# Embedding pooling and three residual blocks: quartered weight pieces, interleaved copies, and five lent rows per sample in one unit

**Profiler page.** The page is one execution under the profiler, slowest core; times in us unless marked ns, Lnnn a source line. Parts: engine busy times, 40 slices in busy tenths (PEclk is TensorE's granted clock), DMA queues, the critical chain, the costliest instruction groups (busy, mean ns, idle before and its releaser), DMA issues.

```text
span 4145.0 us, 60722 instructions
## 1 busy us (share of the span) xinstructions
PE 1986.3 (48%) x9803; PEld 1695.0 (41%) x9803; DVE 810.9 (20%) x1356; ACT 33.4 (1%) x89; POOL 3020.2 (73%) x3206
## 2 busy tenths in 40 slices
PE   0000199302982049710697008950099401997729
PEld 0000087202861048610585007830088201886629
DVE  0010122201222113221122112220122211232301
ACT  0000000000000000000000000000000000000001
POOL 7777777777777777777777777777777777777740
PEclk9999999656996579855898558975599755998869
DMA  2222144331534324342343423434143431546535
GB/s 65 59 64 60 28 131 108 110 96 30 159 80 124 81 62 142 79 130 60 94 112 101 125 41 96 126 98 125 29 130 92 126 96 28 172 121 223 161 131 182
DMA packets 266992, 422.12 MB, mean 102 GB/s; under 512 B 94323, under 2 KB 124356, under 8 KB 266564
## 3 DMA queue, kind: packets, MB, share of 16 engines
q1 hardware_dynamic: 143456, 310.55, 23.0%
q0 software_dynamic: 102400, 105.06, 11.4%
q10 hardware_dynamic: 20708, 2.24, 2.3%
HBM read 417.57 MB, written 0.01 MB: 101 GB/s over the span
## 4 chain that ended last, share of the span: by engine, by line
POOL 45%; PE 19%; issue 17%; SPq 13%; DMA 4%; DVE 1%; POOLq 0%; ACT 0%; DVEq 0%
POOL rows L206 43%; PE sums L394 12%; SPq L525 10%; PE first_sum L364 7%; DMA rows<-in_emb_table,idx_b 2%; POOL shared L206 2%; SPq L174 2%; DMA weights<-in_w 1%; DVE pooled L260 1%; DMA rows<-in_emb_table,idx_a 0%; PE turned L347 0%; DMA shared<-in_emb_table,idx_b 0%; SPq L503 0%; DMA shared<-in_emb_table 0%; POOLq L229 0%
## 5 line engine op out<-in xcount | busy, mean ns | idle before, releaser
L206 POOL DMA_INDIRECT rows<-in_emb_table,idx_a x1792 | 1691.0, 944 | 549.2 <-issue 546.5
L206 POOL DMA_INDIRECT rows<-in_emb_table,idx_b x1280 | 1207.6, 943 | 390.6 <-issue 384.8
L364 PE MATMUL first_sum<-feat,weights 128*128 128x256 f32 (+1 forms) x1872 | 402.8, 373 | 1820.0 <-DVE feat L272 1756.5
L364 PEld LDWEIGHTS first_sum<-feat,weights 128*128 128x128 f32 x1872 | 336.8, 202 | 1863.5 <-issue 1818.9
L394 PE MATMUL sums<-hidden,weights 128*128 128x256 f32 (+1 forms) x4680 | 960.2, 366 | 159.2 <-DMA weights<-in_w 159.2
L394 PEld LDWEIGHTS sums<-hidden,weights 128*128 128x128 f32 x4680 | 824.8, 195 | 295.3 <-issue 198.9
L260 DVE TENSOR_REDUCE pooled<-rows 128x64 f32<-128x512 f32 x384 | 385.4, 1014 | 1519.9 <-DMA rows<-in_emb_table,idx_b 1240.3
L394 PE MATMUL sums<-feat,weights 128*128 128x256 f32 (+1 forms) x2808 | 563.1, 364 | 42.3 <-DMA weights<-in_w 42.3
L394 PEld LDWEIGHTS sums<-feat,weights 128*128 128x128 f32 x2808 | 497.8, 196 | 105.1 <-issue 45.0
L282 DVE SCALAR_TENSOR_TENSOR sums<-sums,vecs,feat 128x256 f32<-128x256 f32 (+1 forms) x351 | 162.6, 463 | 824.6 <-PE sums L394 817.6
L206 POOL DMA_INDIRECT shared<-in_emb_table,idx_b x128 | 120.8, 944 | 39.0 <-issue 39.0
(11 more groups left out here) (17 smaller groups left out, 20.4 us busy)
## 6 DMA issues: line engine op xcount, KB each, us to landing
shared<-in_emb_table SPq DMA_DIRECT2D x8192, 0.2 KB
shared<-in_emb_table ACTq DMA_DIRECT2D x8192, 0.2 KB
weights<-in_w SPq DMA_DIRECT2D x27, 3584.0 KB
weights<-in_w SPq DMA_DIRECT2D x27, 3072.0 KB
weights<-in_w SPq DMA_DIRECT2D x18, 3328.0 KB
weights<-in_w SPq DMA_DIRECT2D x18, 1664.0 KB
rows<-in_emb_table,idx_a POOLq DMA_INDIRECT x1792
rows<-in_emb_table,idx_b POOLq DMA_INDIRECT x1280
```

The costliest lines, as they stand in the source:

```text
L206: return pool.indirect_dma_start(out=to[:, at * DIM:(at + 1) * DIM], out_offset=None, in_=table, in_offset=bass.IndirectOffsetOnAxis(ap=id ...
L364: last = nc.tensor.matmul(first_sum[:, m, 0:N], block_of(j, k, m), feat[:, k, 0:N], start=(k == 0 and m % PER_BANK == 0), stop=(k == CHUNK ...
```

**Timings so far.**

| what | before |
|---|---|
| timed, median of 3 (lowest to highest) | 4148.62 us (4146.34 to 4150.23) |
| the profiled execution's own time | 4146.84 us |
| its span | 4145.0 us |
| GpSimd busy | 3020.2 us (73%), 3206 instructions |
| TensorE matmul busy | 1986.3 us (48%), mean granted clock 0.797 |
| VectorE busy | 810.9 us (20%) |
| ScalarE busy | 33.4 us (1%) |
| mean busy share of the 16 DMA engines, from 0 to 3500 us | 0.27 to 0.36 |
| the same, from 3500 to 4145 us | 0.50 |
| moved by DMA | 422.12 MB, mean 102 GB/s |

**Task.**

```python
pooled = emb_table[x].sum(axis=2)              # x: 2048 x 26 x 8
feat = pooled.reshape(x.shape[0], -1)          # 2048 x 1664
for w1, b1, w2, b2 in blocks:                  # hidden widths 1024, 1024, 512
    h = relu(feat @ w1 + b1)
    feat = relu(h @ w2 + b2 + feat)
return sigmoid(feat @ lin_w + lin_b)
```

**Change tried.** Three parts. First, each of the 12 weight pieces is issued as four DMAs, each a quarter of the piece's row blocks, and spread over the batches of lent rows, so that SP issues at most one part after a batch in a wide pass; TensorE waits for all four parts of a piece. Second, VectorE no longer pools all chunks and then copies all of them: it copies chunk k - 1 right after it has pooled chunk k. Third, in the first unit of each wide pass five rows per sample and field are lent instead of four, so that GpSimd gathers three there; the second unit and the narrow passes keep four. SP and ScalarE now read the row addresses once per band and unit, 20 or 16 at a time in wide passes instead of 32. The lent indices of all passes lie in one tile per field, as before, with bands of different lengths for wide and narrow passes.

```diff
@@ -33,7 +33,8 @@
-    LENT = (4, 4)
+    LENT = {2: ((5, 5), (4, 4)), 1: ((4, 4),)}
     LAST = CHUNKS - 1
     OWN = FIELDS - FPC
     SLOTS = 12
@@ -45,6 +46,23 @@
     ROW_BYTES = DIM * 4
     ROW_SHIFT = ROW_BYTES.bit_length() - 1
     assert OWN % SLOTS == 0 and ROW_BYTES == 1 << ROW_SHIFT
+    def lent(p_units, u, f):
+        return LENT[p_units][u][f]
+    ALL_PASSES = [(p * WIDE, WIDE) for p in range(WIDE_PASSES)] + [
+        (WIDE_PASSES * WIDE + p, 1) for p in range(NARROW_PASSES)]
+    BAND_OF_PASS = {(units, f): QUARTERS * sum(lent(units, u, f) for u in range(units))
+                    for units in (WIDE, 1) for f in range(FPC)}
+    def band_start(p, units, f):
+        wide, narrow = BAND_OF_PASS[WIDE, f], BAND_OF_PASS[1, f]
+        return p * wide if units == WIDE else p * narrow + WIDE_PASSES * (wide - narrow)
+    BAND_ALL = [band_start(PASSES, 1, f) for f in range(FPC)]
     matrices = [w for pair in zip(w1s, w2s) for w in pair]
@@ -56,6 +74,8 @@
         PIECES += ([(i, 0, r_cut, 0, cs), (i, r_cut, rs, 0, cs)] if i == 0 else
                    [(i, 0, rs, 0, c_cut), (i, 0, rs, c_cut, cs)])
     PIECE_COUNT = len(PIECES)
+    PARTS = 4
     assert PIECE_COUNT % WSLOTS == 0
     WSIZE = max((r1 - r0) * (c1 - c0) * P for _, r0, r1, c0, c1 in PIECES)
...
@@ -167,12 +187,11 @@
         table_bytes = table.bitcast(U8).rearrange("v b -> (v b)")
-        def rows_at(engine, f, p, units, q):
-            each = QUARTERS * LENT[f]
-            start = units_before(p, units) * each
+        def rows_at(engine, f, p, units, u, q):
+            start = band_start(p, units, f) + QUARTERS * sum(lent(units, v, f) for v in range(u))
             _, vals = nc.values_load_multi_w_load_instructions(
-                lent_at[f][q:q + 1, bass.ds(start, units * each)], engines=[engine],
+                lent_at[f][q:q + 1, bass.ds(start, QUARTERS * lent(units, u, f))], engines=[engine],
                 min_val=0, max_val=(VOCAB - 1) * ROW_BYTES,
                 skip_runtime_bounds_check_because="every index names a row of the table")
             return vals
@@ -184,13 +203,21 @@
         def row_of(at):
             return table_bytes[bass.ds(at, ROW_BYTES)].rearrange("(a c) -> a c", a=1)
-        def lent_source(f, u0, u1):
-            return r_x[u0 * P:u1 * P, FIELDS - FPC + f, 0:LENT[f]].rearrange("(w q) b -> q w b", q=BANDS)
-        def lent_place(f, u0, u1):
-            each = QUARTERS * LENT[f]
-            return lent_idx[f][:, u0 * each:u1 * each].rearrange("q (w b) -> q w b", b=LENT[f])
+        def lent_source(p, u, f):
+            first, units = ALL_PASSES[p]
+            n = first + u
+            return r_x[n * P:(n + 1) * P, FIELDS - FPC + f, 0:lent(units, u, f)].rearrange(
+                "(j q) b -> q j b", q=BANDS)
+        def lent_place(p, u, f):
+            _, units = ALL_PASSES[p]
+            each = lent(units, u, f)
+            start = band_start(p, units, f) + QUARTERS * sum(lent(units, v, f) for v in range(u))
+            return lent_idx[f][:, start:start + QUARTERS * each].rearrange("q (j b) -> q j b", b=each)
+        LENT_LOADS = [sum(units * FPC for _, units in some) for some in (ALL_PASSES[:1], ALL_PASSES[1:])]
         block = ctx.enter_context(nc.Block())
@@ -219,7 +246,7 @@
                         pool.wait_ge(fields_pooled, BASE + fields_before(p, units))
                         pool.sem_inc(fields_begun, 1)
-                        for b in range(LENT[f], BAG):
+                        for b in range(lent(units, u, f), BAG):
                             column(shared[:, u, f, :], b, idx, u, col + b).then_inc(pool_landed[u][f], 16)
                     else:
@@ -240,6 +267,13 @@
         def _(dve):
             dve.sem_inc(fields_pooled, BASE)
+            def landed_by(p, units, of, u, f):
+                wide, narrow = of(lent(WIDE, u, f)), of(lent(1, 0, f))
+                if units == WIDE:
+                    return (p + 1) * wide
+                return (p + 1) * narrow + WIDE_PASSES * (wide - narrow)
             def pool_fields(p, units, start, end):
                 for n in range(start, end):
                     g, u, f = field_order(units)[n]
@@ -247,11 +281,10 @@
                         dve.wait_ge(chunks_turned, p * CHUNKS + (g + 1))
                     if g == LAST:
-                        if LENT[f] < BAG:
-                            dve.wait_ge(pool_landed[u][f], (p + 1) * ((BAG - LENT[f]) * 16))
-                        for q in range(QUARTERS):
-                            lent_landed = (sp_landed, act_landed)[f][u][q]
-                            dve.wait_ge(lent_landed, (p + 1) * (LENT[f] * BANDS * 16))
+                        dve.wait_ge(pool_landed[u][f], landed_by(p, units, lambda n: BAG - n, u, f) * 16)
+                        for j in range(QUARTERS):
+                            dve.wait_ge((sp_landed, act_landed)[f][u][j],
+                                        landed_by(p, units, lambda n: n, u, f) * (BANDS * 16))
                         source = shared[:, u, f, :]
                     else:
                         dve.wait_ge(rows_landed[n % SLOTS],
@@ -265,11 +298,14 @@
             def one_pass(p, units, early, after, after_units):
                 helped = after is None
-                pool_fields(p, units, early, units * FIELDS)
                 N = units * P
-                for k in range(0 if helped else CHUNKS):
-                    dve.wait_ge(chunks_turned, p * CHUNKS + (CHUNKS + k + 1))
-                    nc.vector.tensor_copy(feat[:, k, 0:N], turned[:, k % 2, 0:N]).then_inc(feat_copied, 1)
+                for k in range(CHUNKS + 1):
+                    pool_fields(p, units, max(early, k * units * FPC), min(k + 1, CHUNKS) * units * FPC)
+                    if k and not helped:
+                        dve.wait_ge(chunks_turned, p * CHUNKS + (CHUNKS + k))
+                        nc.vector.tensor_copy(feat[:, k - 1, 0:N],
+                                              turned[:, (k - 1) % 2, 0:N]).then_inc(feat_copied, 1)
                 blocks = done = 0
                 for i in range(2 * BLOCKS):
                     blk, down = i // 2, i % 2
...
@@ -339,7 +376,8 @@
             pe.wait_ge(vecs_ready, 1)
             def piece_landed(p, j):
-                pe.wait_ge(weight_landed[j % WSLOTS], p * (PIECE_COUNT // WSLOTS * 16) + (j // WSLOTS + 1) * 16)
+                pe.wait_ge(weight_landed[j % WSLOTS],
+                           p * (PIECE_COUNT // WSLOTS * PARTS * 16) + (j // WSLOTS + 1) * PARTS * 16)
             def turn(p, units, k):
                 pe.wait_ge(fields_pooled, fields_before(p, units) + (BASE + (k + 1) * units * FPC))
...
@@ -436,9 +476,9 @@
                 act.wait_ge(fields_pooled, BASE + fields_before(p, units))
                 act.sem_inc(act_fetch_begun, 1)
-                for q in range(BANDS):
-                    at = rows_at(ACT_ENGINE, 1, p, units, q)
-                    for n, (u, j, b) in enumerate(product(range(units), range(QUARTERS), range(LENT[1]))):
+                for q, u in product(range(BANDS), range(units)):
+                    at = rows_at(ACT_ENGINE, 1, p, units, u, q)
+                    for n, (j, b) in enumerate(product(range(QUARTERS), range(lent(units, u, 1)))):
                         act.dma_start(lent_home(u, 1, j, q, b), row_of(at[n])).then_inc(act_landed[u][j], 16)
             def finish(p, units):
@@ -497,11 +537,13 @@
                 sp.dma_start(tile[:, 0:units, :],
                              src.rearrange("(u s) c -> s u c", s=P)).then_inc(done, 16)
-            def load_piece(j):
+            def load_part(j, part):
                 i, r0, r1, c0, c1 = PIECES[j]
-                to = weights[:, j % WSLOTS, 0:(r1 - r0) * (c1 - c0) * P]
-                sp.dma_start(to.rearrange("p (k c) -> p k c", k=r1 - r0),
-                             matrices[i].rearrange("(k p) c -> p k c", p=P)[:, r0:r1, c0 * P:c1 * P]
+                a, z = (r0 + (r1 - r0) * n // PARTS for n in (part, part + 1))
+                width = (c1 - c0) * P
+                to = weights[:, j % WSLOTS, (a - r0) * width:(z - r0) * width]
+                sp.dma_start(to.rearrange("p (k c) -> p k c", k=z - a),
+                             matrices[i].rearrange("(k p) c -> p k c", p=P)[:, a:z, c0 * P:c1 * P]
                              ).then_inc(weight_landed[j % WSLOTS], 16)
             def piece_used(p, j):
@@ -513,36 +555,38 @@
                 else:
                     sp.wait_ge(hidden_summed, p * HID + (HID0[i // 2] + c1))
-            def next_piece(p, j, more):
-                if j + WSLOTS < PIECE_COUNT or more:
+            def next_part(p, j, part):
+                if part == 0:
                     piece_used(p, j)
-                    load_piece((j + WSLOTS) % PIECE_COUNT)
-            def fetch(p, units, q):
-                at = rows_at(SP_ENGINE, 0, p, units, q)
```

(61 more changed lines are left out.)

**Predicted.** SP's queue was to bound six wide passes (503 to 504 us, 510 with 7 us of stalls kept), above GpSimd's 497. The sum was 4149 - 3 + 60 - 37 = 4169 us, range 4100 to 4235.

**Effect.** The kernel now needs 2.8% more time.

The changed kernel takes 4262.8 us (median of 4, 4261.3 to 4266.4) against 4148.4 us before: 1.0276 times the time, interval 1.026 to 1.0293, 114 us slower. The forecast was 4169 us with a range up to 4235.

The account below looks back on a forecast made before the run.

Parts of the forecast that it names:

- GpSimd's pace and what two gathers less could give: Wide passes: 400 gathers at 1.25 us each; two fewer in each of seven passes give 497.2 us a pass, 17.5 us in all.
- SP becomes the limit: Wide passes: a band of 20 and 16 rows costs SP 14.8 us, 32 bands 474 us instead of 409, above GpSimd's 497 in total.
- Quartering and copies take away stalls: SP's wide-pass stage: most of some 65 us of stalls and waits behind large pieces go; 36 added weight issues cost 16 us.
- the forecast with 7 us of stalls kept: SP's stage in a wide pass: 510 us if 7 us of stalls stay, against 503 to 504 us with none.
- From SP's last issue to the last pooled field: End of a wide pass: 4 us until the last field is pooled, added to SP's stage of 4 + 474 + 22 us.
- the 17 us between SP's last issue and the release of the shared tile: End of a wide pass before the change: SP's stage ends at 2487 us, then waits until 2504 us, read as slack.
- The sum itself: Whole kernel: 4149 - 3 + 60 - 37 = 4169 us, with about 60 us added by six wide passes and a first one.
- The first pass: First wide pass: bound by GpSimd, not by SP, with -3 us in the sum.
- The narrow passes: Both narrow passes end on SP; fewer stalls bring them toward GpSimd's 250 us, giving back some 35 us, -37 in the sum.

**Why the prediction was wrong.**

The main cause of the outcome, 114 us slower, is the fifth lent row in the first unit of wide passes. With four rows everywhere and all else as changed, the kernel took 4124.2 us, 23 us less than before; with five, 4262.8 us. The fifth row turns the wide passes from GpSimd's 499.5 us into passes of 519.8 us that SP sets. The prediction had the direction right and the size wrong: it forecast 20 us more.

**GpSimd's pace and what two gathers less could give: right, but beside the point.** The prediction counted 1.25 us a gather and 17.5 us in all. GpSimd spared 14 gathers, left the chain of waits, and spent 150 us waiting for free slots instead of 9.

**SP becomes the limit: right.** The prediction took a straight line through bands of 32 and 16 rows and got 14.8 us for one of 20 and 16; the trace has 14.7, against 12.8 before. Over 32 bands that is 62 us more in a stage that was issuing for 477 of 500 us.

**Quartering and copies take away stalls: right.** 12 whole pieces cost SP 62 us a pass beyond the rows. 48 parts cost 33 us, 22 of them issuing, and most of the rest one wait of about 10 us for TensorE. Each half of this was shown alone, with the five rows in place. With whole pieces in the changed kernel it took 4335 us, and SP needed up to 35.9 us for 72 row issues that take 28 us unhindered. With the copies put back behind all poolings it took 4353 us, and SP waited 143 us in total for TensorE to be done with pieces of the first matrix, against 5. Up to SP's last issue the forecast with 7 us of stalls kept was 507 us from the pass's start; the six passes after the first have 502.8 to 508.6, mean 506.3.

**From SP's last issue to the last pooled field: the step that failed most.** The prediction put 4 us there. Measured in these six passes are 12 to 16 us, mean 13.5: 10.0 to 14.1 until the last rows land, then VectorE's sums. That is 9.5 us in each of six passes, 57 of the 94 us by which the sum was short. The allowance fits the last narrow pass, where no other engine was fetching at the end. The lag hangs on ScalarE: with its last four bands left out and SP's work untouched, the rows landed 1.2 to 1.6 us after their issue and the kernel took 4193 us; with the fifth row at SP alone they landed after 1.3 to 1.7 us, 4188 us. In both ScalarE had stopped 51 us or more before SP; in the changed kernel it stops 2 to 12 us before.

The fifth row did not create this lag; it moved the end of the stage into it. Each one-row fetch is one packet of 256 bytes in the trace (9088 of each on SP's queue and on ScalarE's). Matched in order with SP's issues, the packets of one wide pass of the changed kernel begin 8 to 16 us after their issue from 100 us into the pass for as long as ScalarE fetches too, mean 10. In the kernel before they begin 8 to 23 us after it, mean 12, and yet 0.9 us after it at the end, since ScalarE had stopped 65 us earlier. So the 17 us between SP's last issue and the release of the shared tile, which the prediction read as slack, were slack in that kernel; what it missed is that ScalarE's fifth row moves ScalarE's end too.

**The sum itself: 9 us lost.** By its own terms a pass was 4 + 474 + 22 + 7 + 4 = 511 us, and six of them 69 us over 499.5; the prediction took 60. With the first pass (23 us) and the narrow passes (14 us) below, and 4 us given back by stages a little shorter than 507 us, the misses come to 99 us; the spans of the profiled executions differ by 118.6 us where the timed medians differ by 114.

**The first pass: a missed wait.** The prediction held that GpSimd would set it, and its sum has -3 us for it, against 505.8 us before. It takes 525.7, and the chain in it is ScalarE's queue. These are its issues at the start of the kernel before, and then of the changed one (timeline: start, duration, issues):

```profile
0.73 2.90 ACTq L428 DMA_DIRECT2D lent_idx<-in_r_x  x4
...
9.85 50.13 ACTq L442 DMA_DIRECT2D shared<-in_emb_table  x128
```

```profile
0.73 15.80 ACTq L467 DMA_DIRECT2D lent_idx<-in_r_x  x32
...
21.65 37.06 ACTq L482 DMA_DIRECT2D shared<-in_emb_table  x92
```

The index loads were made one for each pass, unit and field, 32 of them in place of 4, so ScalarE fetches its first row 12 us later, and with five rows its issuing lasts 493 us against 416. Its last row is issued at 514.5 us and lands 10 us later (chain of waits):

```profile
514.55 9.97 DMA shared<-in_emb_table
```

The prediction had examined only SP's queue. This term is 23 us of the miss. The late start alone costs nothing: with four rows everywhere and the same 32 loads the first pass took 505.9 us. With the fifth row at ScalarE alone it took 519.8 us, with the fifth row at SP alone 505.0.

**The narrow passes: right in kind, too large in size.** 37 us were in the sum, 23 came. The first fell from 269.0 to 252.7 us, close to GpSimd's pace; the second only from 266.5 to 259.4, since SP still sets its end.

**The costs do not add.** Against four rows everywhere, the fifth row costs 7 us at ScalarE alone, 64 at SP alone, and 139 at both. SP alone makes its stage too long; ScalarE's fifth row is nearly free while SP has time left, and makes SP's rows land later once SP is the last. The prediction summed SP's queue by itself.

What in the hardware couples the two streams is not settled by these runs. The Trainium skill, page "DMA: Bandwidth & Descriptors", section "Issuing engines are not separate DMA queues", says that DMAs issued by SP, ScalarE and GpSimd run on the same 16 DMA engines and interleave; by that the streams can hold each other up, and the trace agrees, as SP's rows land 10.5 us late with ScalarE's stream running until shortly before and 1.3 us late without it. But GpSimd's gathers run on in both cases, so sharing alone does not say which streams hold each other up. Its section "Why a DMA increments its semaphore by 16 and not by 1" adds that a transfer issued by SP or ScalarE uses only as many of the 16 as its shape divides into, the lowest-numbered ones. If that gives a one-row fetch a single DMA engine, both streams and a share of the weights would queue on the same one. The single packet of each fetch fits this; the trace here does not tell the DMA engines apart, so this part stays argued.

**What to carry to other kernels.**

Before work is lent from the engine that sets the pace to a queue beside it, measure that queue's free time up to the landing of its last transfer, and take the landing time from the stretch in which the other queues are busy too, if the change lets them run as long: here rows landed about 1 us after their issue at the quiet end of a stage and 10 us or more after it where both queues ran to the end. Work it out for each queue that receives work and for the first stage by itself, where start-up loads come on top. When parts of a change pull in different directions, try them apart: two parts of this one are worth 23 us together, and the third hides that.

**What the hardware showed that was not expected.**

- At the end of a wide pass after the first, one-row fetches issued on SP's queue land 1.2 to 2.4 us after their issue when ScalarE's stream has been over for 30 us or more, 4.0 and 6.0 us after it at 28 and 19 us (both with the copies behind all poolings), and 10.0 to 14.1 us after it when ScalarE has stopped only 2 to 12 us before. In the first pass ScalarE's own last rows land 10 us late although SP had stopped 22 us before.
- ScalarE's stream is not the only thing that delays such rows: at the end of the first narrow pass of the kernel before, ScalarE had been done for 44 us and SP's last rows took 7.6 us. Weight pieces are issued to the end of that pass and only in the first three quarters of the others. That the weights make this delay is argued, not tested.
- A weight transfer of 1.5 to 3.5 MB in the queue holds up the issue of later one-row transfers: single issues that take 0.23 us took up to 6.1 us behind whole pieces, and at most 2.8 us behind the quarters of the changed kernel (3.7 us in any of the five other kernels with quarters).
- Reading the row addresses in two smaller reads rather than one costs about 0.45 us per band for SP (13.2 against 12.8 us for 32 rows) and about 0.9 us for ScalarE (444 against 415 us over 32 bands).
